# Row strips of fp32 for the rotated q and k, and logits in pairs of heads, in a gated cross-attention layer on eight cores

## The chip, the cores and the metric

The kernel runs on the 8 cores of one Trainium2 chip. Each core computes one of the 8 samples of the batch, so there is no traffic between cores. The metric is the device time of the slowest core in microseconds (us). A core has TensorE (PE, matrix products, with weight loads as PEld), VectorE (DVE), ScalarE (ACT), GpSimd (POOL) and SyncE (SP, which issues DMAs), which run at the same time and wait for each other on semaphores.

## The reference

For each sample x has 256 tokens of 512 values, the context 256 tokens of 256 values. One gated layer of cross-attention and one gated feed-forward follow each other:

```python
q = rope((layernorm(x) @ Wq).reshape(256, 32, 16), pos)       # 32 heads of depth 16
k, v = split(ctx @ Wkv);  k = rope(k, pos)
w = softmax(q @ k.T / 4)                                       # per head, 256 x 256
x = x + tanh(g_xattn) * ((w @ v) @ Wout + bout)
# the feed-forward: gate and up (1408 x 512), down (512 x 1408), rows of weights and of activations
# rounded to fp8 (e4m3) by their own largest magnitude, silu(gate) * up
x = x + tanh(g_ffn) * quantised_ffn(layernorm(x))
```


## The kernel before

The program is written by hand in the order of each engine, with semaphores. Its stages on a core:

- **Front.** x, the context and the projections are loaded; DVE normalises x, PE turns it and projects q and k in two halves of heads (`project`, L1032), then v (L1058) and the bias of the output (L1123). DVE rotates each half (`rope`, L753 to L765) into `rotated`, whose 128 rows are (pair of the depth, head), not heads.
- **Stacks.** For logits each head needs its depth on rows. The kernel writes every rotated value as a sum of three bf16 parts (ACT L568 and L573, DVE L775, POOL or DVE `third_part` L494 and L779). SP saves the parts to a scratch in DRAM (`save`, L397) and reads them back with the heads on the free axis (`fan_out`, L404), into `k_stack` and `q_stack`: 6 terms of 16 rows, 96 rows of bf16. A product over 96 rows is then the sum of the six largest cross products of the parts.
- **Heads.** 32 heads in 34 slots s. PE computes logits (L1067) of head s into one of two banks, DVE their maxima per token (L814). Two slots later PE computes the transposed logits (L1079), adds the negated maxima as products with an identity (L1081), and ACT takes the exponential (L613) into `pT`. For every four heads (a quad) PE multiplies by v (`values`, L1095, four heads on four column strips, fp32), ACT copies, PE turns, DVE divides by the sums (L820, L823), and at the end PE projects.
- **Weights beside the heads.** The 15 units of feed-forward weights (11 of gate and up, 4 of down) are gathered (POOL L457) or loaded (SP L389), reduced (DVE L698), scaled (L702, L707, L708), rounded to fp8 steps (ACT L543, POOL L489 or DVE L713, DVE L720, POOL L481), turned by PE (L1016) and copied by ACT (L551). Tables of slots say when each unit gets each step, and each engine does the steps of slot s behind its work for head s:

```python
MAX_AT = [-8, -5, 0, 3, 6, 8, 10, 13, 17, 20, 22, 26, 28, 32, 39]
INVERT_AT = [-7, 0, 1, 4, 7, 9, 12, 16, 18, 22, 24, 27, 32, 33, 40]
SCALE_AT = [-7, 0, 1, 5, 8, 9, 13, 16, 18, 22, 25, 27, 33, 33, 40]
STEP_AT = [-6, 2, 2, 8, 10, 14, 16, 10, 22, 21, 27, 22, 35, 37, 41]
SUM_AT = [-5, 2, 4, 8, 10, 14, 17, 18, 22, 23, 29, 32, 36, 39, 42]
TURN_AT = [1, 7, 9, 11, 16, 19, 20, 22, 25, 28, 33, 36, 36, 50, 52]
POOL_FLOORS = [2, 4, 5, 7, 9, 11]
```

  The first seven units, the ninth, tenth, twelfth and thirteenth are of gate and up (`gu_rows`), the others of down (`d_rows`). On DVE a slot is: inversions, the maximum of head s, every fourth slot (10, 14, ...) the division of a quad, then factors, floors (those not in `POOL_FLOORS`), reductions, and sums; a unit of gate and up has its second sum one slot later.
- **Behind the heads** come the output projection, the second layer norm and the feed-forward (L1192, L1214).

## Time and profile before

| | us |
|---|---|
| median of 3 runs (lowest, highest) | 180.03 (179.9, 180.87) |
| the profiled execution | 180.98 |
| its span on the slowest core (7) | 179.4 |
| spans of the other cores | 172.4 to 178.1 |

| engine | busy us | share of the span |
|---|---|---|
| PE | 117.8 | 66% |
| PEld | 78.2 | 44% |
| DVE | 142.6 | 79% |
| ACT | 83.1 | 46% |
| POOL | 92.8 | 52% |

Busy times are sums over the whole span and say little by themselves, since the stages have different limits. A view by stretches tells which engine is full in which stage; a view of waits tells what an engine stood for; the timeline gives the single instructions, with the idle time ahead of them and its releaser in brackets. PEclk is the granted clock of TensorE as a share of 2.4 GHz; in the trace it is at 1.2 or at 2.4 GHz at any moment. An fp32 matrix product appears as two records.

### The profile page before, as it was taken

To read this page: it belongs to the slowest core of one execution; us is meant where nothing else is said; L and a number is where in the kernel's file an instruction comes from. 1 tells how busy PE (TensorE), PEld (TensorE's weight loads), DVE (VectorE), ACT (ScalarE), POOL (GpSimd) and SP (SyncE) were. 2 spreads that over 40 slices of the span, in tenths; PEclk is the share of its full clock that TensorE was granted. 3 is DMA by queue.
4 is the path that set the end of the run, shared out by engine and by line. 5 is a ranking of instruction groups with operands and counts; after the bars stand their busy time and mean duration, and the time that the engine had idled before them with its cause. 6 is when DMAs were issued, how large, how long until landed. Compare 5 with 4: busy or idle time off the path is not lost.

```text
span 179.4 us, 3030 instructions; the slowest of 8 cores (172.4 to 179.4 us)
## 1 busy us (share of the span) xinstructions
PE 117.8 (66%) x812; PEld 78.2 (44%) x812; DVE 142.6 (79%) x264; ACT 83.1 (46%) x134; POOL 92.8 (52%) x60
## 2 busy tenths in 40 slices
PE   4428999004589425959636867669983989634792
PEld 4416883003355304726424445543432943433362
DVE  1365889602999269999995999999699999999953
ACT  0036522500866607455461856959325825655110
POOL 2085223460297716945958696485317029957500
PEclk9957999655857995586955799995799699999579
DMA  3888589797789950316305500000004600000003
GB/s 80 185 263 243 180 127 261 156 182 228 170 170 160 316 231 2 119 33 246 119 0 208 234 2 2 4 0 0 0 0 137 251 0 0 0 0 4 4 0 117
DMA packets 9706, 19.88 MB, mean 111 GB/s; under 512 B 1470, under 2 KB 4952, under 8 KB 9305
## 3 DMA queue, kind: packets, MB, share of 16 engines
q1 hardware_dynamic: 7545, 13.00, 28.1%
q0 software_dynamic: 1584, 5.77, 10.5%
q10 hardware_dynamic: 560, 0.92, 2.2%
q8 instruction: 7, 0.11, 0.3%
q14 instruction: 10, 0.08, 0.2%
HBM read 17.57 MB, written 2.11 MB: 110 GB/s over the span
## 4 chain that ended last, share of the span: by engine, by line
PE 23%; issue 21%; DMA 19%; DVE 17%; POOL 11%; ACT 4%; SPq 3%; DVEq 1%; POOLq 0%; ACTq 0%
POOL w_q L481 7%; DMA gu_rows<-in_w_gu,idx_sb 6%; DMA k_scratch<-pT 5%; DMA q_stack<-q_scratch 5%; PE ps L1192 4%; DMA idx_sb<-in_down_idx 4%; PE ps L1214 3%; PE ps L1025 3%; DVE negmax L814 3%; PE ps L1095 2%; DVE w_amax L698 2%; DVE gu_rows L720 2%; PE ps L1016 2%; SPq L404 2%; POOL h L489 2%
## 5 line engine op out<-in xcount | busy, mean ns | idle before, releaser
L814 DVE TENSOR_REDUCE negmax<-ps 128x2 bf16<-128x512 f32 x32 | 21.5, 681 | 11.4 <-PE ps L1067 11.4
L1067 PE MATMUL ps<-k_stack,q_stack 96*128 96x256 bf16 x64 | 15.3, 333 | 18.5 <-DMA q_stack<-q_scratch 11.8
L613 ACT ACTIVATE pT<-ps 128x512 f32<-128x512 f32 x32 | 18.9, 597 | 13.1 <-PE ps L1081 12.8
L481 POOL TENSOR_TENSOR w_q<-gu_rows,w_step 128x1024 bf16<-128x1024 f32 x7 | 17.7, 2529 | 13.1 <-DVE gu_rows L720 13.1
L1079 PE MATMUL ps<-q_stack,k_stack 96*128 96x256 bf16 x64 | 20.2, 329 | 2.3 <-ACT pT L613 2.3
L1016 PE MATMUL ps<-ident_bf,w_q 128*128 128x128 bf16 x132 | 12.0, 242 | 13.4 <-POOL w_q L481 8.1
L1081 PE MATMUL ps<-ident_bf,negmax 128*128 128x128 bf16 x128 | 20.3, 255 | 0.0
L457 POOL DMA_INDIRECT gu_rows<-in_w_gu,idx_sb x11 | 11.3, 1031 | 13.0 <-DMA idx_sb<-in_down_idx 7.2
L698 DVE TENSOR_REDUCE w_amax<-gu_rows 128x2 f32<-128x1024 f32 x11 | 13.3, 1212 | 5.1 <-DMA gu_rows<-in_w_gu,idx_sb 5.0
L1016 PEld LDWEIGHTS ps<-ident_bf,w_q 128*128 128x128 bf16 x132 | 9.3, 108 | 17.8 <-issue 17.5
L1081 PEld LDWEIGHTS ps<-ident_bf,negmax 128*128 128x128 bf16 x128 | 15.0, 117 | 3.0
L720 DVE SCALAR_TENSOR_TENSOR gu_rows<-gu_rows,w_factor,w_step 128x512 f32<-128x512 f32 x14 | 15.9, 1138 | 0.2
L1067 PEld LDWEIGHTS ps<-k_stack,q_stack 96*128 96x128 bf16 x64 | 5.6, 112 | 24.0 <-issue 23.6
L543 ACT ACTIVATE w_step<-gu_rows,w_shifted 128x512 f32<-128x512 f32 x14 | 9.3, 714 | 14.2 <-DVE w_factor L708 14.2
L1025 PE MATMUL ps<-ident 128*128 128x128 f32 x76 | 12.3, 332 | 4.2 <-POOL ident_bf L449 2.3
L489 POOL TENSOR_SCALAR h<-h 128x1024 f32<-128x1024 f32 x3 | 8.7, 2906 | 11.6 <-ACT h L543 11.6
L1025 PEld LDWEIGHTS ps<-ident 128*128 128x128 f32 x76 | 11.7, 245 | 4.3 <-issue 4.3
L481 POOL TENSOR_TENSOR w_q<-gu_rows,h 128x1024 bf16<-128x1024 f32 x4 | 9.9, 2464 | 5.6 <-DVE gu_rows L720 5.3
L1192 PE MATMUL ps<-guT,hT 128*128 128x512 bf16 (+1 forms) x48 | 10.2, 361 | 2.4 <-DVE k_stack L906 1.4
L551 ACT COPY guT<-ps 128x1024 bf16<-128x1024 bf16 x11 | 11.1, 1006 | 1.2 <-PE ps L1016 1.2
L1095 PE MATMUL ps<-pT,v_aug 128*17 128x256 f32 x128 | 11.1, 477 | 0.7 <-ACT pT L613 0.7
L489 POOL TENSOR_SCALAR w_step<-w_step 128x1024 f32<-128x1024 f32 (+1 forms) x3 | 9.3, 3102 | 2.4 <-ACT w_step L543 2.4
(127 smaller groups left out, 277.9 us busy)
## 6 DMA issues: line engine op xcount, KB each, us to landing
k_stack<-k_scratch SPq DMA_DIRECT2D x12, 128.0 KB, 3.8
q_stack<-q_scratch SPq DMA_DIRECT2D x12, 128.0 KB, 7.0
d_rows<-in_w_down SPq DMA_DIRECT2D x2, 704.0 KB
rope_space<-in_w_down SPq DMA_DIRECT2D x2, 704.0 KB, 4.7
wq_sb<-in_wq SPq DMA_DIRECT2D x1, 1024.0 KB
wout_sb<-in_wout SPq DMA_DIRECT2D x1, 1024.0 KB, 12.9
k_scratch<-pT SPq DMA_DIRECT2D x6, 128.0 KB, 6.1
q_scratch<-pT SPq DMA_DIRECT2D x6, 128.0 KB, 3.5
```

What stands on the lines that cost most here:

```text
L481: nc.gpsimd.tensor_tensor(unit_cols(u, w_q), unit_rows(u).rearrange("p w d -> p (w d)"), unit_steps(u), ALU.subtract).then_inc(w_quant, 1)
L489: nc.gpsimd.tensor_scalar(step, step, STEP_FLOOR, None, ALU.max).then_inc(w_floored_pool, 1)
L613: nc.scalar.activation(pT[:, head % (2 * QUAD)], ps[:, T_BANK + head % 2].rearrange("p (k n) -> p k n", n=N), ACT.Exp, scale=HD ** -0.5).t ...
L698: nc.vector.tensor_reduce(unit_numbers(u, w_amax), unit_rows(u), AX.X, ALU.max, apply_absolute_value=True).then_inc(w_max, 1)
L720: nc.vector.scalar_tensor_tensor(out=rows[:, w, :], in0=rows[:, w, :], scalar=unit_numbers(u, w_factor)[:, w:w + 1], in1=step[:, w * cols: ...
L814: nc.vector.tensor_reduce(negmax[:, s % QUAD], ps[:, S_BANK + s % 2].rearrange("p (t n) -> p t n", n=N), AX.X, ALU.max, negate=True).then_ ...
L1016: mm = nc.tensor.transpose(ps[:, turn_bank(u, n)].bitcast(BF16)[:, b * P:(b + 1) * P], q[:, (b0 + b) * P:(b0 + b + 1) * P], ident_bf[:])
L1025: nc.tensor.matmul(ps[:, bank, 0:P], ident[:], ident[:], start=True, stop=True)
L1067: mm = nc.tensor.matmul(ps[:, S_BANK + head % 2, t * N:(t + 1) * N], stack["q"][0:ROWS, head, t * P:(t + 1) * P], stack["k"][0:ROWS, head, ...
L1079: nc.tensor.matmul(cols, stack["k"][0:ROWS, head, kt * P:(kt + 1) * P], stack["q"][0:ROWS, head, :], start=True, stop=False)
L1081: mm = nc.tensor.matmul(cols[:, t * P:(t + 1) * P], negmax[:, head % QUAD, t:t + 1].broadcast_to([P, P]), ident_bf[:], start=False, stop=( ...
L1192: mm = nc.tensor.matmul(ps_dst[:, lo:lo + cols], hT[:, t, k, :], guT[:, first + k, lo:lo + cols], start=(k == 0), stop=(k == DK - 1))
```

## The change

The stacks hold the rotated fp32 values themselves. `rotated` gets another order of rows (strip, pair of the depth, slot), by another order of the columns of Wq and Wkv on the host and of the rates, so that the rows of one strip hold the heads with head % 4 equal to the strip. SP then fills each half of a stack with eight moves from SBUF to SBUF (`fill_stack`), without DRAM. A head lies on 16 rows at the start of one of four strips of 32 rows, in slot head // 4. All splitting into bf16 parts goes, and with it three instructions on POOL (their waits stay ahead of two gathers), eight on ACT and five on DVE. PE takes two heads at once: logits of heads s and s + 1 in even slots, token block by token block, each head on its own strip and in its own bank; the transposed logits and the corrections of the two heads s - 2 and s - 1 behind them. The corrections are two products of 256 columns for a head where there were four of 128.

```diff
-        rope_space = sb("rope_space", [P, 3, TILES, N])
+        rope_space = sb("rope_space", [P, 4, TILES, N])
         rotated = {"k": rope_space[:, 0], "q": rope_space[:, 1]}
-        stack = {c: sb(c + "_stack", [P, H, N], BF16) for c in "qk"}
+        stack_space = {c: sb(c + "_stack", [P, QT * I]) for c in "qk"}
+        stack = {c: stack_space[c][:, 0:QUADS * N].rearrange("p (s n) -> p s n", n=N) for c in "qk"}
...
+            def fill_stack(c, half):
+                sp.wait_ge(roped[c], 4 * half + 4)
+                for g in range(QUAD):
+                    for m in range(2):
+                        dst = stack[c][g * STRIP + m * HALF:g * STRIP + (m + 1) * HALF, half * SLOTS:(half + 1) * SLOTS]
+                        sp.dma_start(dst, rotated[c][g * STRIP:(g + 1) * STRIP, 2 * half + m]).then_inc(stacked[c][half], 16)
             for half in range(HALVES):
-                save("k", half, 0)
...
-                fan_out("q", half, 2)
+                fill_stack("k", half)
+                fill_stack("q", half)
...
-            third_part("k", 0)
+            pool.wait_ge(roped["k"], 4)
             gather(2)
-            third_part("k", 1)
+            pool.wait_ge(roped["q"], 4)
             gather(3)
             quantise(0)
-            third_part("q", 1)
...
-                if head < 2 * QUAD:
-                    parts_here = {0: saved["k"][0], 1: saved["k"][1], 3: saved["q"][0], 4: saved["q"][1]}.get(head, [])
-                    for done in parts_here:
-                        act.wait_ge(done, 16)
-                else:
+                if head >= 2 * QUAD:
                     act.wait_ge(pv_done, head // QUAD - 1)
...
+            def logits(first):
+                if first >= 2:
+                    pe.wait_ge(max_done, first)
+                else:
+                    pe.wait_ge(roped["k"], 4 * HALVES - 1)
                 for t in range(QT):
-                    mm = nc.tensor.matmul(ps[:, S_BANK + head % 2, t * N:(t + 1) * N], stack["q"][0:ROWS, head, t * P:(t + 1) * P],
-                                          stack["k"][0:ROWS, head, :], start=True, stop=True)
-                mm.then_inc(s_full, 1)
+                    for head in (first, first + 1):
+                        mm = nc.tensor.matmul(ps[:, S_BANK + head % 2, t * N:(t + 1) * N], head_rows("q", head)[:, t * P:(t + 1) * P],
+                                              head_rows("k", head), start=True, stop=True)
+                        if t == QT - 1:
+                            mm.then_inc(s_full, 1)
+            def exponents(first):
+                pe.wait_ge(max_done, first + 2)
+                if first >= 2:
+                    pe.wait_ge(exp_done, first)
...
                 for kt in range(QT):
+                    for head in (first, first + 1):
+                        nc.tensor.matmul(ps[:, T_BANK + head % 2, kt * N:(kt + 1) * N], head_rows("k", head)[:, kt * P:(kt + 1) * P],
+                                         head_rows("q", head), start=(kt == 0), stop=False)
+                for head in (first, first + 1):
+                    rows = ps[:, T_BANK + head % 2].rearrange("p (k n) -> p k n", n=N)
                     for t in range(QT):
+                        mm = nc.tensor.matmul(rows[:, :, t * P:(t + 1) * P], negmax[:, head % QUAD, t:t + 1].broadcast_to([P, P]),
+                                              ident_bf[:].unsqueeze(1).broadcast_to([P, QT, P]), start=False, stop=(t == QT - 1))
+                    mm.then_inc(st_full, 1)
...
-                    logits(s)
-                if LAG <= s < H + LAG:
+                    if s % 2 == 0:
+                        logits(s)
+                if LAG <= s < H + LAG and s % 2 == 0:
                     exponents(s - LAG)
```

Here `head_rows(c, head)` is `stack[c][g * 32:g * 32 + 16, head // 4]` with g = head % 4.

The program of PE from the bias (L1123 before, L1070 after) on. Before, L1067 are logits, L1016 weight transposes, L1079 and L1081 transposed logits and corrections:

```order
L1123 MATMUL ps<-bout_sb,ones 128x512
L1067 MATMUL ps<-k_stack,q_stack 128x256 x4
L1016 MATMUL ps<-ident_bf,w_q 128x128 x8
L1067 MATMUL ps<-k_stack,q_stack 128x256 x2
L1079 MATMUL ps<-q_stack,k_stack 128x256
L1081 MATMUL ps<-ident_bf,negmax 128x128 x2
L1079 MATMUL ps<-q_stack,k_stack 128x256
L1081 MATMUL ps<-ident_bf,negmax 128x128 x2
L1067 MATMUL ps<-k_stack,q_stack 128x256 x2
L1079 MATMUL ps<-q_stack,k_stack 128x256
L1081 MATMUL ps<-ident_bf,negmax 128x128 x2
```

After, the same are L1007, L946, L1023 and L1028:

```order
L1070 MATMUL ps<-bout_sb,ones 128x512
L1007 MATMUL ps<-k_stack,q_stack 128x256 x4
L946 MATMUL ps<-ident_bf,w_q 128x128 x8
L1007 MATMUL ps<-k_stack,q_stack 128x256 x4
L1023 MATMUL ps<-q_stack,k_stack 128x256 x4
L1028 MATMUL ps<-ident_bf,negmax 128x2x128 x4
L1007 MATMUL ps<-k_stack,q_stack 128x256 x4
L1023 MATMUL ps<-q_stack,k_stack 128x256 x4
L1028 MATMUL ps<-ident_bf,negmax 128x2x128 x4
```

Logits of one head (two products) ahead of the exponents of another have become logits of two heads (four products) ahead of the exponents of two.

The queue of SP behind the loads, before (L397 saves a part, L404 fans one out):

```order
L386 DMA bout_sb<-in_bout 1x512
L397 DMA k_scratch<-pT 128x2x256 x2
L404 DMA k_stack<-k_scratch 16x4096 x3
L397 DMA k_scratch<-pT 128x2x256
L404 DMA k_stack<-k_scratch 16x4096 x2
L397 DMA q_scratch<-pT 128x2x256 x2
L404 DMA k_stack<-k_scratch 16x4096
L397 DMA q_scratch<-pT 128x2x256
L404 DMA q_stack<-q_scratch 16x4096 x6
```

And after (L388 is a move of `fill_stack`):

```order
L376 DMA bout_sb<-in_bout 1x512
L388 DMA k_stack<-rope_space 8x4x256 x8
L388 DMA q_stack<-rope_space 8x4x256 x8
L388 DMA k_stack<-rope_space 8x4x256 x8
L388 DMA q_stack<-rope_space 8x4x256 x8
L379 DMA d_rows<-in_w_down 128x1408
```

36 transfers of 128 KB through DRAM, with waits for saves between them, have become 32 of 32 KB within SBUF that wait for nothing but the rotations.

## Rows read from the trace of the kernel before

**Rows 1.** By stretch: from:to, length, each engine's busy us, then as named ahead.

```profile
core 7: us, PE busy (x) PEld busy (x) DVE busy (x) ACT busy (x) POOL busy (x), PEclk, DMA share, GB/s
19.00:31.00 12.00, 12.00 (x46) 8.13 (x44) 10.58 (x21) 4.83 (x8) 3.36 (x4) 1.00 0.78 171
31.00:42.90 11.90, 0.06 (x1) 0.03 (x1) 3.44 (x6) 2.31 (x5) 5.59 (x4) 0.57 0.92 201
43.60:54.00 10.40, 7.55 (x54) 5.29 (x56) 10.19 (x17) 7.04 (x10) 5.48 (x2) 0.66 0.83 171
54.00:65.00 11.00, 7.40 (x82) 4.51 (x74) 5.94 (x14) 6.00 (x10) 7.12 (x4) 0.89 0.99 271
65.00:119.50 54.50, 36.66 (x331) 25.21 (x332) 51.31 (x83) 31.19 (x51) 36.61 (x16) 0.78 0.24 83
```

**Rows 2.** Timeline of the front: start us, us, engine, line, operation [idle before it].

```profile
22.96 3.62 PE L1032 MATMUL ps<-token_cols,wq_sb 128*128 128x256 f32 x16
...
22.96 0.69 DVE L765 TENSOR_TENSOR rope_space<-rope_space 128x512 f32<-128x512 f32 x1
...
29.94 1.12 PE L1123 MATMUL ps<-bout_sb,ones 1*128 1x512 f32 x2
...
31.95 2.62 SPq L404 DMA_DIRECT2D q_stack<-q_scratch  x6
...
42.90 1.01 PE L1067 MATMUL ps<-k_stack,q_stack 96*128 96x256 bf16 x4 [11.84 <-DMA q_stack<-q_scratch]
```

**Rows 3.** Maxima (L814) on cores 6 and 7: ns min/median/max, first and last start.

```profile
core 6 of [0, 1, 2, 3, 4, 5, 6, 7], span 172.4 us
...
L814 DVE TENSOR_REDUCE negmax<-ps x32: 665/681/693, 39.3 to 114.0; 128x2 bf16<-128x512 f32 x32
...
core 7 of [0, 1, 2, 3, 4, 5, 6, 7], span 179.4 us
...
L814 DVE TENSOR_REDUCE negmax<-ps x32: 665/681/693, 43.6 to 118.8; 128x2 bf16<-128x512 f32 x32
```

**Rows 4.** Fan-outs (L404).

```profile
DMA to landing us min/median/max: 2.8/5.1/8.3
```

**Rows 5.** Waits from 43 to 126 us: total us, times, longest.

```profile
DVE negmax L814 <- PE ps L1067: 11.4, 3, 9.2
...
PE ps L1016 <- POOL w_q L481: 5.4, 4, 2.0
...
DVE w_amax L698 <- DMA gu_rows<-in_w_gu,idx_sb: 5.0, 1, 5.0
```

**Rows 6.** Timeline of single products, as in group 2.

```profile
90.08 0.67 DVE L814 TENSOR_REDUCE negmax<-ps 128x2 bf16<-128x512 f32 x1
...
90.89 0.59 PE L1067 MATMUL ps<-k_stack,q_stack 96*128 96x256 bf16 x2 [2.38 <-DVE negmax L814]
...
109.81 1.06 PE L1095 MATMUL ps<-pT,v_aug 128*17 128x256 f32 x16
...
110.80 0.39 PE L1067 MATMUL ps<-k_stack,q_stack 96*128 96x256 bf16 x2
...
113.93 0.61 PE L1016 MATMUL ps<-ident_bf,w_q 128*128 128x128 bf16 x8
...
114.37 0.39 PE L1067 MATMUL ps<-k_stack,q_stack 96*128 96x256 bf16 x2
...
115.05 0.38 PE L1067 MATMUL ps<-k_stack,q_stack 96*128 96x256 bf16 x2
```

**Rows 7.** DVE's weight work: ns min/median/max, first and last start.

```profile
L698 DVE TENSOR_REDUCE w_amax<-gu_rows x11: 1203/1211/1222, 18.7 to 114.4; 128x2 f32<-128x1024 f32 x11
...
L707 DVE TENSOR_SCALAR w_shifted<-w_inverse x15: 138/158/2352, 20.7 to 133.5; 128x2 f32<-128x2 f32 x11, 128x1 f32<-128x1 f32 x4
...
L713 DVE TENSOR_SCALAR w_step<-w_step x8: 681/884/2531, 27.2 to 145.8; 128x1024 f32<-128x1024 f32 x5, 128x1408 f32<-128x1408 f32 x3
...
L720 DVE SCALAR_TENSOR_TENSOR gu_rows<-gu_rows,w_factor,w_step x14: 736/746/3235, 32.4 to 127.5; 128x512 f32<-128x512 f32 x14
```

More of the change, by code:

```diff
@@ L118 @@
 CHUNKS = [(lo, min(512, I - lo)) for lo in range(0, I, 512)]
-def terms_of(terms, part):
-    return [t for t, of in enumerate(terms) if of == part]
 def at(slots, s):
@@ L213, in space @@
             return [flat[:, n * cols:(n + 1) * cols] for n in range(names)]
-        stack_space = {c: stack[c][:].rearrange("p h n -> p (h n)").bitcast(F32) for c in "qk"}
         gate_sb = space(stack_space["q"], QT, I)
@@ L273, in flamingo_layer @@
         roped = {c: sem(c + "_roped") for c in "qk"}
-        split = {c: [sem(f"{c}_split{half}") for half in range(HALVES)] for c in "qk"}
-        saved = {c: [[sem(f"{c}_saved{half}{part}") for part in range(PARTS)] for half in range(HALVES)] for c in "qk"}
         stacked = {c: [sem(f"{c}_stacked{half}") for half in range(HALVES)] for c in "qk"}
@@ L1280 @@
     }
[L1282 removed]
+    axis = pair_of_row() // (HALF // 2)
     in_maps = []
```

103 lines of the change are left out of this document (19 added, 84 removed).

## The prediction

> **What bounds the kernel now.** I read the cores first, then the engines by stage, then the waits of one stage, and last the single instructions. The profiled execution took 180.98 us: a span of 179.4 us on core 7 and 1.6 us around it. The median of the runs is 180.03 us, so what comes out against the profile is lowered by 0.95 us at the end.
>
> By stage [rows 1]: from 19 to 31 us PE is busy without a gap (12.00 of 12.00 us). From 31 to 42.9 us it does nothing (0.06 us), and DVE has only 3.44 us of work. From 43.6 to 119.5 us the heads run, and DVE is the engine at its limit: 10.19 of 10.4 us, then 5.94 of 11 us with DMA at 0.99, then 51.31 of 54.5 us, while PE has 36.66 us. After the last head come 60 us of output projection and feed-forward, which the diff doesn't touch.
>
> The hole is one wait: PE's first logits wait 11.84 us for q's stack [rows 2], the end of a chain of splitting, saving and fanning out. Is a later start a later end? Cores 6 and 7 answer it [rows 3]. The first maximum starts at 39.3 us on core 6 and at 43.6 us on core 7, the last at 114.0 and 118.8 us, the spans are 172.4 and 179.4 us. The heads take 74.7 and 75.2 us: what the start loses, the end loses too, and no less. So an earlier first logit counts in full, unless the heads themselves become slower. That is the whole question.
>
> **The front: what goes.** Gone are eight casts on ACT, four first rests and a third part on DVE, three third parts on POOL, 12 saves and 24 fan-outs. All fall into a stretch where PE had the longest work (12.00 us against 10.58 on DVE) or into the hole itself. In their place SP issues 8 moves of 32 KB for each of four fills. Half 0 of q is the late one: its rope sum ends at 22.96 + 0.69 = 23.65 us [rows 2]. The diff takes a first rest out ahead of it, but the rope waits for PE's projection anyway, so I leave it there. Six issues took 2.62 us, 0.44 each, so eight take 3.5 us: 27.1 us. From issue to landing the old fan-outs took between 2.8 and 8.3 us [rows 4], behind their own 128 KB neighbours: 29.9 to 35.4 us. PE is done with the bias at 29.94 + 1.12 = 31.06 us. By the short landing PE is the later one; the old middle of 5.1 us would make it 32.2. I take the short one plus 0.5 us, since gathers still share the engines. The first maximum then starts 1.15 us after the first product (below), at 32.2 us instead of 43.6 [rows 3]: **-11.4 us, with the 0.5 as +0.5** (bounds -11.4 and -7.2). DVE is ready by then too: from 19 us until the first maximum it has 10.58 + 3.44 = 14.0 us of work [rows 1], now five instructions less, which ends near 31 us with the waits for PE's projection (last half of q at 22.96 + 3.62 = 26.6 us [rows 2]).
>
> **The load of DMA behind it.** Half 1 of the stacks was fanned out just ahead of w_down, wout and a gather, and DVE waited 5.0 us for that gather [rows 5]. Now 0.5 MB in short moves ran long before. w_down, wout and the gather remain (2.2 MB, 8 us at the 271 GB/s of [rows 1]). I take half of the wait: **-2.5 us** (bounds 0 and -5.0).
>
> **The price: products in fp32.** A bf16 product of 256 columns takes one record 0.11 us after the last: a head's logits, exponents and corrections run in 0.68 us at 2.4 GHz (starts at 114.37 and, next head, 115.05 [rows 6]), at 1.2 GHz in twice that. An fp32 product of 256 columns has two records of (3.62 - 0.16) / 16 = 0.216 us [rows 2]. Depth saves nothing: the bias product has depth 1 and takes 0.56 us a record for 512 columns, with its lag [rows 2]. So logits of a pair are 8 records: 1.73 us in a row, or 0.86 us if the two strips run side by side. No row shows row strips; the nearest are the values, which lie on four column strips. Their 16 fp32 records end in 1.06 us, a lag of 0.16 aside 0.9 us or four rounds of 0.22 [rows 6]. I take side by side, by that row. Going from one layout of strips to another costs something: after the values the next logits start 0.07 us before the modelled end (110.80 against 110.87), after full-array transposes 0.17 us before it (114.37 against 114.54), so 0.1 us a change, twice a pair [rows 6]. The Trainium skill, TensorEngine Tiling (Array Packing), Key Properties, says that tiles run independently of each other but that a change of the tiling mode drains the engine, and the second half speaks against this change; the two starts above agree with it, and it asks for no more than they do.
>
> A pair then costs PE, at 2.4 GHz, 2 x 0.86 for logits and exponents, 0.43 for four corrections of 256 columns, 0.2 for the changes: 2.35 us against 1.36. The rest of the stage (eight groups of values at 1.06, 90 transposes at 0.06, turns and projection some 4 us) is 1.1 us a pair. 3.5 us stand against DVE's (10.19 + 5.94 + 51.31) / 16 = 4.2 us [rows 1]: PE stays the lesser load. But **the wait changes its place**. A pair fills both banks of logits, so the next pair's logits can only start when both maxima of this pair are done. Before, one head's logits ran while the other head was reduced. Now DVE, after the second maximum, has only the weight work of that odd slot to fill the time until the new logits stand. That time is 0.14 (DVE's maximum ends at 90.75, PE starts at 90.89 [rows 6]), 0.1 for the change, 0.86, the lag 0.16 and 0.15 until DVE starts: **1.4 us** at 2.4 GHz, 2.3 us at 1.2.
>
> The work in the odd slots comes from the tables of slots with the times of [rows 7]. A reduction is 1.21 us (1.6 for a unit of w_down, by its columns), factors 2 x 0.16, a floor 0.69 or 0.88, a sum 0.75 (1.7), an inversion about as long as a factor. For slots 1, 3, ..., 29 that is 0.3, 2.1, 1.05, 0, 1.05, 0.9, 1.9, 0.9, 2.1, 0, 0.16, 1.66, 0.3, 1.2, 1.7. Taken from 1.4 us where it is less, 8.1 us stay open over the 15 pairs; from 2.3 us, 19.2 us. The granted clock of the stage is 0.78 [rows 1], with idle stretches ahead of the low parts; PE gets two fifths more to do, so I weight 80 to 20: 10.3 us. The waits for logits after the start, 11.4 - 9.2 = 2.2 us [rows 5], are in it: +8.1. DVE's sums last up to 3.2 us beside POOL [rows 7], which lengthens some covers: **+7.5 us** (bounds +4 and +17).
>
> One more: PE stands behind POOL and ACT at the weight transposes, 5.4 us for POOL alone [rows 5]. Before, DVE had a head in hand while that lasted; now the pair behind it is what DVE waits for. Six of the first ten transposes sit in odd slots, right ahead of the next logits, but weight data comes with more slack when DVE idles: **+2 us** (bounds 0 and +5.4).
>
> **Sum:** -11.4 + 0.5 - 2.5 + 7.5 + 2 = -3.9, so 177.1 us against the profile and, less 0.95, **176 us**. The likeliest case's own range is 171 to 180.
>
> What a page adds, in a sentence of its own: by the Trainium skill, TensorE: Matmul & The Clock Gate, Part 3, four row tiles of bf16 reached 3.07 times the speed of one, so a pair would by that be somewhat short of 2 times; as an estimate that is 0.1 us more for the logits of a pair and 1.5 us in all, which the range holds.
>
> **Rivals.**
> 1. *The strips run one after the other* (slower). The 8 records of a pair's logits take 1.73 us at 2.4 GHz, the place is again DVE's wait after the second maximum: 0.14 + 0.1 + 1.73 + 0.16 + 0.15 = 2.3 us, 19.2 us open. PE's pair becomes 3.46 + 0.43 + 0.2 + 1.1 = 5.2 us, over DVE's 4.2, which adds some 6 us where DVE has little in the even slot. -11.4 + 0.5 - 2.5 + 19.2 + 6 - 2.2 = +9.6: 190 us. It decides from about 1.4 us for the logits of a pair on. For it: no row has row strips, and every strip needs weight loads of 128 columns. Against it: transposes of 128 columns follow each other at 0.06 us and the column strips overlap fully.
> 2. *The pairs eat the gain* (about no change). The low clock stays as frequent as now (a mean of 0.78 is 56 of 100 at the full level: 0.56 x 8.1 + 0.44 x 19.2 - 2.2 = +10.8) and +3 of the transposes' waits come through: -11.4 + 0.5 - 2.5 + 13.8 = +0.4, so 180.4 us. For it: both sums come from a schedule laid for single heads.
> 3. *The covers hold better* (170 us or less): the landing is short, the gather's 5 us go, DVE's waits take what POOL's contention cost.
> 4. *PE stays at 1.2 GHz through the heads* (slower): a pair takes 2 x 3.5 = 7 us, 16 of them 112 us against 75.2: +36.8 - 13.4, near 203 us. For it: no row shows the clock beside row strips. Against it: beside the column strips of the values the rows at 109.81 and 114.37 run at the full level [rows 6].
>
> **How the numbers follow.** The forecast 0.57, rival 1 0.15, rival 2 0.15, rival 3 0.08, rival 4 0.05. Faster by over 0.5% means under 179.1 us (half a per cent is about what a measurement of this kernel can tell from none): 0.54 of the forecast, 0.08 of rival 3 and 0.02 of rival 2 make 0.64. Within half a per cent are 0.10 (0.08 of rival 2, 0.02 of the forecast). Slower are 0.26: rivals 1 and 4 (0.20), 0.05 of rival 2, 0.01 of the forecast. The range of 170 to 184 us leaves out rivals 1 and 4 and a part of 3.
>
> **What would show it.** The first logits at 31 to 32 us, with PE or the last move as their releaser; the records of two heads starting within 0.02 us of each other and a round each 0.22 us; DVE's waits for logits at 8 to 12 us spread over many pairs, longest at the slots without work (7, 19, 21); the heads taking 79 to 83 us from first to last maximum; the granted clock of that stage above 0.85; the wait for the gather gone or under 3 us; the last 60 us as before. Starts of a pair's records 0.2 us apart would mean rival 1, a clock of 0.5 rival 4. First logits after 34 us would mean that the moves land late.

## The result: slower, and not faster as forecast

| | before | after |
|---|---|---|
| median of the runs, us | 179.97 (178.49 to 180.87) | 186.16 (185.69 to 187.3) |
| ratio, 95% interval | | 1.034 (1.026 to 1.043) |
| profiled execution, us | 180.98 | 186.23 |
| span of the slowest core, us | 179.4 (core 7) | 184.7 (core 0) |

The forecast was 176 us in a range of 170 to 184. The time lies above the range. In some executions the cores of one die run slower than those of the other: the medians and ranges here are of all executions, the ratios and intervals of the undisturbed ones alone.

Where the 5.3 us between the two spans came from can be read at three points of each core: the start of the first maximum of a head, the end of the last, and the end of the span. The maxima of after (L744 is what L814 was) stand in this answer by tile, for core 0 (ns min/median/max, first and last start):

```profile
L744 DVE TENSOR_REDUCE negmax<-ps x32: 662/690/692, 34.6 to 122.1; 128x2 bf16<-128x512 f32 x32
```

Against the rows of core 7 before [rows 3] the first maximum comes 9.0 us earlier (34.6 for 43.6). The last one ends at 122.8 for 119.5. So the heads take 88.2 us for 75.9, which is 12.3 us more, and what is behind them takes 61.9 for 59.9 us. -9.0 + 12.3 + 2.0 = +5.3 us. So that no single core decides, the table below gives the same for every kernel of this study, as the median over its eight cores, worked out from the traces: the first maximum's start, the time from there to the end of the last maximum ("heads"), the rest, the granted clock of TensorE in the heads, and how long VectorE is busy in them.

| kernel | time, us | first maximum | heads | rest | clock in heads | DVE busy in heads |
|---|---|---|---|---|---|---|
| before | 180.0 | 42.6 | 75.6 | 58.3 | 0.75 | 67.4 |
| after | 186.2 | 33.9 | 85.9 | 60.2 | 0.66 | 63.4 |
| before_pair | 180.8 | 42.9 | 77.0 | 57.7 | 0.76 | 67.7 |
| fp32_single | 208.0 | 33.7 | 104.7 | 62.9 | 0.55 | 60.4 |
| bf16_pair | 171.0 | 33.0 | 76.6 | 58.0 | 0.66 | 69.0 |
| bf16_single | 172.1 | 32.9 | 75.0 | 59.8 | 0.64 | 67.7 |
| max2 | 179.9 | 34.6 | 79.7 | 59.3 | 0.70 | 63.4 |
| warm8 | 209.9 | 34.2 | 113.3 | 59.2 | 0.65 | 60.0 |
| fp32_fullrows | 188.7 | 35.4 | 91.7 | 59.0 | 0.95 | 63.3 |
| bf16_fullrows | 175.7 | 34.1 | 79.9 | 57.8 | 0.76 | 69.2 |
| split | 180.7 | 36.0 | 82.8 | 59.7 | 0.65 | 66.7 |
| split_max2 | 179.2 | 36.1 | 78.7 | 60.8 | 0.67 | 67.0 |
| bf16_max2 | 168.8 | 33.3 | 73.0 | 59.2 | 0.68 | 65.2 |
| bf16_max2_queues | 167.7 | 32.1 | 71.8 | 59.5 | 0.70 | 66.5 |

By the medians: the start gains 8.7 us, the heads lose 10.3, the rest loses 1.9. That is 3.5 us for the median core, where the slowest cores differ by 5.3 us. The time is that of the slowest core, so two kernels can differ by some us more or less in their times than in these columns; heads are compared with heads below. The cores of warm8 fall into two groups: six have 0.65 and 113 us in the heads, cores 0 and 3 have 0.72 and 105.

**The front of after**, from the timeline of core 0 (start us, us, engine, line, operation, [idle before it]):

```profile
22.81 1.89 PE L962 MATMUL ps<-ctx_sb,wkv_sb 128*128 128x256 f32 x8
...
24.94 0.69 DVE L711 TENSOR_TENSOR rope_space<-rope_space 128x512 f32<-128x512 f32 x1
25.71 5.67 SPq L388 DMA_DIRECT2D q_stack<-rope_space  x8
...
31.52 1.12 PE L1070 MATMUL ps<-bout_sb,ones 1*128 1x512 f32 x2
33.38 1.13 PE L1007 MATMUL ps<-k_stack,q_stack 16*128 16x256 f32 x8 [0.74 <-DMA q_stack<-rope_space]
34.59 0.69 DVE L744 TENSOR_REDUCE negmax<-ps 128x2 bf16<-128x512 f32 x1 [1.65 <-PE ps L1007]
```

The hole of 11.84 us [rows 2] has shrunk to 0.74 us (0.74 to 1.86 on the eight cores, median 1.0). The move issues cost more than was assumed: eight take 5.67 us, 0.71 each, against 0.44 for the fan-outs of [rows 2]. The first pair's eight records at full clock take 1.13 us.

**The heads of after**, by stretch on core 0, and the waits of its whole span:

```profile
core 0: us, PE busy (x) PEld busy (x) DVE busy (x) ACT busy (x) POOL busy (x), PEclk, DMA share, GB/s
43.00:54.00 11.00, 10.12 (x64) 6.03 (x62) 7.90 (x13) 4.78 (x9) 6.68 (x4) 0.50 0.66 213
54.00:65.00 11.00, 7.81 (x65) 4.98 (x66) 7.38 (x15) 6.01 (x10) 5.39 (x3) 0.66 0.14 49
65.00:122.80 57.80, 46.19 (x359) 28.05 (x353) 40.93 (x72) 28.62 (x47) 34.77 (x15) 0.68 0.24 75
69.00:78.50 9.50, 9.50 (x58) 5.04 (x50) 6.17 (x12) 4.67 (x8) 4.75 (x3) 0.50 0.31 71
95.00:105.00 10.00, 8.68 (x67) 5.17 (x71) 6.66 (x14) 5.13 (x9) 5.41 (x3) 0.50 0.51 192
```

```profile
engine line waited for: us in total, times, longest us
DVE negmax L744 <- PE ps L1007: 26.2, 15, 3.1
```

VectorE was at its limit in these stretches before, with 51.31 of 54.5 us in the long one [rows 1]; now it has 40.93 of 57.8. It waits for logits in 15 places, 26.2 us in all. That includes 1.65 us at the start, so 24.5 us lie inside the heads, where before it was 2.2 us [rows 5]. In the first stretch TensorE is nearly full, 10.12 of 11 us, and the granted clock there is 0.50, that is, 1.2 GHz without a break. From 69 to 78.5 us it is busy without a gap (9.50 of 9.50 us) and still at 0.50, so idle time is not what holds the clock down there. Over the heads the clock is 0.66 for 0.75. On the other side the gather's wait of 5.0 us [rows 5] is gone and VectorE's own work has become 4 to 5 us shorter (62.2 us on this core, where core 7 before had 67.4). That is why 22 us more of waits cost only 10 to 12 us.

How the strips run is seen in two more pieces of the same timeline, one at either level of the clock:

```profile
42.65 2.08 PE L1007 MATMUL ps<-k_stack,q_stack 16*128 16x256 f32 x8 [1.60 <-DVE negmax L744]
...
44.87 0.69 DVE L744 TENSOR_REDUCE negmax<-ps 128x2 bf16<-128x512 f32 x1 [0.50 <-PE ps L1007]
...
104.56 0.64 PE L1007 MATMUL ps<-k_stack,q_stack 16*128 16x256 f32 x2
104.59 0.64 PE L1023 MATMUL ps<-q_stack,k_stack 16*128 16x256 f32 x2
104.99 0.64 PE L1007 MATMUL ps<-k_stack,q_stack 16*128 16x256 f32 x2
105.02 0.64 PE L1023 MATMUL ps<-q_stack,k_stack 16*128 16x256 f32 x2
...
110.21 0.38 PE L1007 MATMUL ps<-k_stack,q_stack 16*128 16x256 f32 x2
110.24 0.38 PE L1023 MATMUL ps<-q_stack,k_stack 16*128 16x256 f32 x2
110.42 0.38 PE L1007 MATMUL ps<-k_stack,q_stack 16*128 16x256 f32 x2
110.45 0.38 PE L1023 MATMUL ps<-q_stack,k_stack 16*128 16x256 f32 x2
...
114.14 0.69 DVE L744 TENSOR_REDUCE negmax<-ps 128x2 bf16<-128x512 f32 x1
...
116.25 0.69 DVE L744 TENSOR_REDUCE negmax<-ps 128x2 bf16<-128x512 f32 x1 [0.48 <-PE ps L1007]
```

Logits (L1007) of two heads and exponents (L1023) of two others start within 0.03 us of each other: four strips side by side, a round of four every 0.43 us at 104.56 and every 0.21 us at 110.21. So the strips do all that was hoped of them, and at the low clock each round takes twice as long. At 42.65 the price of that is seen: the maximum before ended at 42.50 us, the next starts at 44.87, 2.37 us from maximum to maximum. At full clock it is 1.42 us (114.83 to 116.25). VectorE's weight work fills a part of either.

That is the time when nothing else stands ahead of the logits on TensorE. At several of the longest waits something does:

```profile
94.43 0.68 DVE L744 TENSOR_REDUCE negmax<-ps 128x2 bf16<-128x512 f32 x1
...
95.12 1.01 PE L946 MATMUL ps<-ident_bf,w_q 128*128 128x128 bf16 x8 [0.94 <-ACT guT L519]
96.06 0.80 PE L1007 MATMUL ps<-k_stack,q_stack 16*128 16x256 f32 x2
...
98.31 0.69 DVE L744 TENSOR_REDUCE negmax<-ps 128x2 bf16<-128x512 f32 x1 [3.12 <-PE ps L1007]
```

The second maximum ends at 95.11 us and frees the banks, but eight weight transposes (L946) come first, and the logits start at 96.06. VectorE stands for 3.12 us.

### The profile page after: what moved, and what is told of

Its sections match the earlier page's. It is cut to its first block, busy times and chain, and to the rows that moved or that the text cites. A ratio compares the mean times of both kernels' runs of the same rounds, so it can differ in the third digit from the quotient of the medians.

```text
span 184.7 us, 3048 instructions; the slowest of 8 cores (175.9 to 184.7 us)
## 1 busy us (share of the span) xinstructions
PE 142.0 (77%) x876; PEld 91.3 (49%) x876; DVE 131.8 (71%) x259; ACT 79.1 (43%) x126; POOL 88.7 (48%) x57
## 4 chain that ended last, share of the span: by engine, by line
PE 47%; DVE 21%; issue 20%; DMA 5%; SPq 3%; ACT 2%; DVEq 1%; ACTq 0%
PE ps L1007 12%; PE ps L1023 6%; PE ps L1042 5%; PE ps L1028 4%; PE ps L1140 4%; PE ps L955 4%; DVE negmax L744 4%; DMA x_sb<-in_x 3%; PE ps L946 3%; PE ps L962 3%; SPq L388 3%; PE ps L1075 2%; DVE w_amax L644 2%; DMA q_stack<-rope_space 1%; DVE gu_rows L666 1%
## 5 line engine op out<-in xcount | busy, mean ns | idle before, releaser
L744 DVE TENSOR_REDUCE negmax<-ps 128x2 bf16<-128x512 f32 x32 | 21.8, 685 | 26.2 <-PE ps L1007 26.2
L1007 PE MATMUL ps<-k_stack,q_stack 16*128 16x256 f32 x128 | 27.7, 568 | 14.3 <-DVE negmax L744 13.5
L1023 PE MATMUL ps<-q_stack,k_stack 16*128 16x256 f32 x128 | 28.9, 589 | 0.0
L1007 PEld LDWEIGHTS ps<-k_stack,q_stack 16*128 16x128 f32 x128 | 16.9, 271 | 19.7 <-issue 18.8
L946 PE MATMUL ps<-ident_bf,w_q 128*128 128x128 bf16 x132 | 13.8, 266 | 9.5 <-ACT guT L519 4.9
L955 PE MATMUL ps<-ident 128*128 128x128 f32 x76 | 15.9, 400 | 4.2 <-POOL ident_bf L423 2.3
L946 PEld LDWEIGHTS ps<-ident_bf,w_q 128*128 128x128 bf16 x132 | 10.8, 120 | 16.9 <-issue 16.5
L1023 PEld LDWEIGHTS ps<-q_stack,k_stack 16*128 16x128 f32 x128 | 17.6, 282 | 1.1 <-issue 0.3
L955 PEld LDWEIGHTS ps<-ident 128*128 128x128 f32 x76 | 15.2, 308 | 4.3 <-issue 4.3
L1028 PE MATMUL ps<-ident_bf,negmax 128*128 128x256 bf16 x64 | 14.6, 374 | 0.0
L1042 PE MATMUL ps<-pT,v_aug 128*17 128x256 f32 x128 | 13.4, 560 | 0.0
## 6 DMA issues: line engine op xcount, KB each, us to landing
wq_sb<-in_wq SPq DMA_DIRECT2D x1, 1024.0 KB, 11.4
```

Of the source, the lines that this page charges most:

```text
L744: nc.vector.tensor_reduce(negmax[:, s % QUAD], ps[:, S_BANK + s % 2].rearrange("p (t n) -> p t n", n=N), AX.X, ALU.max, negate=True).then_ ...
L946: mm = nc.tensor.transpose(ps[:, turn_bank(u, n)].bitcast(BF16)[:, b * P:(b + 1) * P], q[:, (b0 + b) * P:(b0 + b + 1) * P], ident_bf[:])
L955: nc.tensor.matmul(ps[:, bank, 0:P], ident[:], ident[:], start=True, stop=True)
L1007: mm = nc.tensor.matmul(ps[:, S_BANK + head % 2, t * N:(t + 1) * N], head_rows("q", head)[:, t * P:(t + 1) * P], head_rows("k", head), sta ...
L1023: nc.tensor.matmul(ps[:, T_BANK + head % 2, kt * N:(kt + 1) * N], head_rows("k", head)[:, kt * P:(kt + 1) * P], head_rows("q", head), star ...
L1028: mm = nc.tensor.matmul(rows[:, :, t * P:(t + 1) * P], negmax[:, head % QUAD, t:t + 1].broadcast_to([P, P]), ident_bf[:].unsqueeze(1).broa ...
```

## The experiments

Two questions. Which part of the change costs: the order in pairs, the strips, or fp32? And why is TensorE's clock low, and is that what the loss is made of?

### One part at a time: fp32_single, bf16_pair, bf16_single, before_pair

fp32_single puts the order of single heads back:

```diff
-                    for head in (first, first + 1):
-                        mm = nc.tensor.matmul(... head_rows("q", head)[:, t * P:(t + 1) * P], head_rows("k", head), ...)
+                    mm = nc.tensor.matmul(... head_rows("q", head)[:, t * P:(t + 1) * P], head_rows("k", head), ...)
...
-                    if s % 2 == 0:
-                        logits(s)
+                    logits(s)
```

> The changed kernel with its fp32 strips and its fills, but with one head at a time on PE (logits of s, exponents of s - 2), as before the change. Theory A, the pair is what costs (DVE waits after the second maximum, 26.2 us in 15 waits on the slowest core): with single heads DVE's waits for logits fall under 8 us, the heads (first to last maximum) take 76 to 80 us instead of 88.2, the time is near 177 us. Theory B, fp32 work of PE at a low granted clock (0.64 in the heads against 0.78 before) is what costs: a head alone has 8 fp32 records that overlap worse than a pair's 16, so PE becomes the bound, the heads take over 92 us and the time is 190 us or more. Theory C, both in equal parts: 183 to 188 us.

Measured: 207.97 us (205.47 to 209.15), ratio to before 1.152 (1.138 to 1.165), as theory B had it. Pairs are worth 22 us to the fp32 products. Without them VectorE waits for logits in 26 places, and TensorE never leaves 1.2 GHz on the slowest core:

```profile
core 7: us, PE busy (x) PEld busy (x) DVE busy (x) ACT busy (x) POOL busy (x), PEclk, DMA share, GB/s
34.00:139.00 105.00, 102.02 (x500) 55.23 (x501) 58.67 (x106) 44.26 (x69) 49.93 (x23) 0.50 0.24 77
```

bf16_pair keeps strips, moves and pairs, and lets the last sum of the rotation write bf16, so the stacks and products are bf16:

```diff
-                nc.vector.tensor_tensor(y, y, z, ALU.add).then_inc(roped[c], 1)
+                nc.vector.tensor_tensor(rounded[c][:, 2 * half:2 * half + 2], y, z, ALU.add).then_inc(roped[c], 1)
...
-                        sp.dma_start(dst, rotated[c][g * STRIP:(g + 1) * STRIP, 2 * half + m]) ...
+                        sp.dma_start(dst, rounded[c][g * STRIP:(g + 1) * STRIP, 2 * half + m]) ...
```

> The changed kernel, pairs and strips kept, but the rotated values are rounded to bf16 by the rope sum and the stacks hold that alone: the two lower parts of q and k are left out, so a product has one record of 256 columns where fp32 has two of twice the time. Theory A (the pair): each wait after a second maximum is only shorter by the shorter logits, 4 records against 8: DVE still waits for logits at least 12 us, time 177 to 182 us. Theory B (fp32 work at a low clock): DVE waits 3 to 8 us, heads 76 to 79 us, time 171 to 175 us.

Measured: 170.98 us (170.6 to 175.0), ratio 0.951 (0.943 to 0.959), as theory B had it. Against after this is 15 us. bf16_single is the same with the order of single heads:

> Both undone on the new front: bf16 of one part (the lower parts of q and k are left out) and single heads. What the front alone is worth: the heads should take what they took before or less (75 us, less up to 5 us of the wait for a gather), the first maximum comes at 33 to 35 us as in the changed kernel, so 168 to 172 us. If it stays over 175 us the gain of the front doesn't reach the end and something behind it (gathers, POOL) takes it back.

Measured: 172.09 us (171.54 to 172.27), ratio 0.959 (0.951 to 0.967). Both have the front of after (first maximum at 33 us) and the heads of before (76.6 and 75.0 us for 75.6). So moves and strips by themselves bring the whole gain at the front, over 9 us, and cost at most 1 us in the heads. The waits of bf16_pair, slowest core, and its heads:

```profile
DVE negmax L746 <- PE ps L1009: 6.6, 7, 1.8
```

```profile
core 1: us, PE busy (x) PEld busy (x) DVE busy (x) ACT busy (x) POOL busy (x), PEclk, DMA share, GB/s
33.00:109.70 76.70, 49.03 (x383) 23.37 (x382) 68.56 (x109) 43.63 (x69) 50.91 (x23) 0.66 0.33 104
```

The clock is 0.66, that of after, and yet it costs next to nothing: 49.03 us of TensorE lie beside 68.56 us of VectorE. In this kernel the low clock is a loss only where TensorE's work is long enough to be waited for.

before_pair goes the other way, the kernel before with its six-term stacks, its front, and the order in pairs:

```diff
-            def logits(head):
-                if head >= 2:
-                    pe.wait_ge(max_done, head - 1)
+            def logits(first):
+                if first >= 2:
+                    pe.wait_ge(max_done, first)
```

> The kernel before with the order of the changed one alone: logits and exponents are issued in pairs of heads, from the stacks of six bf16 terms as before. In the bf16 runs pairs were 1.1 us faster than single heads (170.98 against 172.09). If pairing itself is free, 178.5 to 180.5 us; if pairs expose the second maximum as the prediction had it, +4 us or more, 183 us or more.

Measured: 180.77 us (179.49 to 181.7), ratio 1.007 (1.002 to 1.012). A little outside what was expected for free: pairing costs that kernel about 1.2 us, and its heads take 77.0 us for 75.6.

### The wait behind the second maximum: max2

The pair's two maxima are taken one after the other on VectorE, and the weight work of both slots stands behind them, where TensorE is at the next logits:

```diff
-                if s < H:
-                    dve.wait_ge(s_full, s + 1)
-                    ...
+                if s < H and s % 2 == 0:
+                    for head in (s, s + 1):
+                        dve.wait_ge(s_full, head + 1)
+                        ...
```

> The changed kernel with one edit on DVE: the two maxima of a pair are taken one after the other, and the weight work of both slots comes behind them, so that two slots of weight work (2.9 us on average) instead of the odd one stand beside the next pair's logits. Theory A (what costs is that only the odd slot covers a pair's logits): DVE's waits for logits fall from 26.2 to under 12 us, the heads from 88 to 77 to 80 us, time 174 to 179 us. Theory B (PE is the bound in the heads at its low clock, so the wait is there wherever DVE stands): waits stay over 18 us, time within 2 us of 186.

Measured: 179.87 us (177.76 to 181.84; its runs spread too far for an interval). 6.3 us less than after, about the time of before. On the slowest core:

```profile
DVE negmax L744 <- PE ps L1007: 18.0, 9, 3.7
```

The waits behind the maximum are real and a part of them can be covered with work that is there anyway. Some three fifths of what the heads lost come back (79.7 us for 85.9, where before had 75.6). 18.0 us still wait in nine places, so theory A's 12 was not reached and the time is just above its range: TensorE's work at the low clock holds a part, as theory B had it. The clock rose a little as well, from 0.66 to 0.70, so not all of the gain need be the better cover.

### Is it the clock? warm8, fp32_fullrows, bf16_fullrows

warm8 adds work of the whole array where TensorE waits for the maximum:

```diff
+                for n in range(8):
+                    nc.tensor.matmul(ps[:, T_BANK + n % 2] ..., ident_bf[:], ident_bf[:].unsqueeze(1).broadcast_to([P, QT, P]), start=True, stop=True)
                 pe.wait_ge(max_done, first + 2)
```

> The changed kernel with eight more bf16 products of the whole array (128 rows, 256 columns) for each pair of heads, issued into the T banks while TensorE waits for the second maximum of the pair; nothing is left out. Theory A (the loss in the heads is TensorE's clock: 0.66 of full speed there against 0.75 before): the added products keep the engine busy in its waits, the granted clock in the heads rises to 0.85 or more, a pair's products take 1.1 us rather than 2.1 us, and the time falls from 186 to about 176 us. Rival B (the loss is the amount of fp32 work, whatever the clock): the added products lie on the path between maximum and exponents; 16 pairs at 0.9 us (full clock) to 1.7 us (1.2 GHz) give 195 to 210 us.

Measured: 209.86 us (208.59 to 210.75). Theory A fell. The clock in the heads is 0.65 on six cores and 0.72 on two, where the cores of after have 0.64 to 0.70; 0.85 was expected. The added products (L1019 below) lie on the path, as the rival had it: the heads take 113.3 us on the six cores and 105.1 on the two, against the 85.9 of after, 1.7 and 1.2 us for each of 16 pairs. From the timeline of core 0, one of the two with the higher clock, and its heads:

```profile
68.56 2.06 PE L1007 MATMUL ps<-k_stack,q_stack 16*128 16x256 f32 x8
70.56 1.89 PE L1019 MATMUL ps<-ident_bf 128*128 128x256 bf16 x8
72.37 2.08 PE L1024 MATMUL ps<-q_stack,k_stack 16*128 16x256 f32 x8
```

```profile
core 0: us, PE busy (x) PEld busy (x) DVE busy (x) ACT busy (x) POOL busy (x), PEclk, DMA share, GB/s
34.00:139.20 105.20, 95.14 (x616) 56.20 (x617) 59.35 (x112) 42.84 (x68) 51.29 (x24) 0.72 0.25 77
```

TensorE is busy for 95.14 of 105.20 us here and still has stretches at 1.2 GHz, in which the added products themselves take 1.89 us. A busy share near the top did not bring the full clock as long as strip products stood among the rest.

fp32_fullrows takes the strips away and leaves the rest but for the clearing of the stacks at the start. Each product reads all 128 rows, so it computes the sum over a slot's four heads and its output is not the reference's:

```diff
-                return stack[c][g * STRIP:g * STRIP + HD, slot]
+                return stack[c][:, slot]
```

> The changed kernel, but every product of the heads takes all 128 rows of the stack (cleared first by GpSimd) instead of one strip of 16: it computes the sum over four heads instead of one head, so the output is not the reference's. Nothing lies side by side any more, so at full clock a pair's logits should take about 2.2 us instead of the 1.13 us that the trace of the changed kernel shows. Theory A (strips are what lowers the clock: a strip uses a part of the array): the clock in the heads rises to 0.85 or more, so a pair costs about what it costs now at 1.2 GHz (2.08 us) and the time is 185 to 192 us. Rival B (the clock stays at about 0.66 whatever the rows): a pair takes 3 to 4 us, 1.5 us more in each of two places of 16 pairs, and the time is 215 us or more.

Measured: 188.7 us (187.29 to 189.29), ratio to before 1.046 (1.038 to 1.054). The clock rose from 0.66 to 0.95. On core 3:

```profile
85.83 1.95 PE L1011 MATMUL ps<-k_stack,q_stack 128*128 128x256 f32 x8
87.61 1.89 PE L1027 MATMUL ps<-q_stack,k_stack 128*128 128x256 f32 x8
```

```profile
core 3: us, PE busy (x) PEld busy (x) DVE busy (x) ACT busy (x) POOL busy (x), PEclk, DMA share, GB/s
35.40:126.40 91.00, 78.55 (x489) 61.05 (x488) 61.41 (x107) 42.45 (x68) 48.68 (x22) 0.94 0.28 88
```

These lines are the heart of the case. Eight fp32 records one after the other over the whole array take 1.95 us at 2.4 GHz. A pair's eight on two strips take 2.08 us at 1.2 GHz (42.65 above). What a pair gains by lying side by side, it loses by the clock. Where logits and exponents of two pairs meet on four strips, as at 104.56, the strips are ahead. By the medians of the cores that keeps the heads of after 5.8 us shorter (85.9 for 91.7); the times of the two kernels differ by 2.5 us.

bf16_fullrows is the same edit in bf16_pair, again sums over four heads:

> The run bf16_pair with products that take all 128 rows of the stack (cleared first) instead of strips of 16: it computes sums over four heads, so the output is not the reference's. The same step in fp32 brought the granted clock in the heads from 0.66 to 0.95. If it is the strips that keep the clock down, it rises to 0.9 or more here as well, and since one bf16 product of full rows at full clock takes what two side by side take at 1.2 GHz, the time stays within 2 us of bf16_pair's 171 us or falls by the faster negmax, value and turning products to 166 to 169 us. If it was the longer fp32 passes that raised the clock, it stays at 0.66 to 0.75 and the time is 172 us or more.

Measured: 175.73 us (174.61 to 177.97; no interval). The clock rose from 0.66 to 0.76, the level of before, and not to 0.9; the median time rose by 4.7 us, and the heads take 79.9 us for 76.6. Neither branch of the expectation held as written: strips do lower the clock in bf16 too, and the length of the products counts beside it, since full rows give 0.95 in fp32 and 0.76 in bf16. For bf16 products at this load, strips at the low clock are the better choice.

### Cheaper products of nearly the same precision: split, split_max2

Each rotated value is written as a high and a low bf16 part, side by side in the same rows of the stack (the same eight moves of the same bytes), and a product is three bf16 products of one strip. The product of the two low parts is left out.

```diff
+            SPLIT = ((0, 0), (0, 1), (1, 0))
...
-                    for head in (first, first + 1):
-                        ... head_rows("q", head)[:, t * P:(t + 1) * P], head_rows("k", head), start=True, stop=True)
+                    for (x, y), head in ((xy, head) for xy in SPLIT for head in (first, first + 1)):
+                        ... head_rows("q", head)[:, x, t * P:(t + 1) * P], head_rows("k", head)[:, y], start=(x + y == 0), stop=(x == 1))
```

> The changed kernel with each rotated value as two bf16 parts (the value rounded, and the rest, rounded) side by side in the same stack rows of the same 1 KB, and each product as three bf16 products of one strip (high by high, high by low, low by high) instead of one fp32 product; pairs, strips and moves stay. What is left out is the product of the two low parts and what lies below the second part. Theory A (the heads are bound by what a strip product costs TensorE at the low clock): bf16_pair shows a pair's four products in about 0.65 us against 2.0 us of fp32, three times that is 1.3 to 1.9 us, so the gain lies between nothing and the 15 us of bf16_pair: 175 to 181 us, plus some 1 us at the front for the two added steps per half. Rival B (three products cost what one fp32 product does): 186 to 188 us.

Measured: 180.67 us (179.12 to 184.26), ratio to before 1.001 (0.997 to 1.006): no difference from before, 5.5 us better than after. The front pays 2.1 us for the two steps (first maximum at 36.0 for 33.9), the heads gain 3.1. For the median core that leaves a gain of 1.5 us (178.5 for 180.0 us); the rest is that the slowest core of after lies further behind its median.

> The run split with the two maxima of a pair taken one after the other and the weight work of both slots behind them. That order gave back 6.3 us in the fp32 kernel and 2.2 us in the bf16 one. Theory A: something between, 3 to 5 us under split, 171 to 177 us, which would beat the kernel before. Rival B (as in split): 180 to 182 us.

Measured: 179.22 us (176.88 to 180.29), beside a before of 180.99 (179.09 to 183.13). The ranges overlap and there is no interval, so it is not shown to be faster than before. The 3 to 5 us under split did not come. The medians lie 1.5 us apart, and the ranges of these two overlap too.

### A version that beats both: bf16_max2, bf16_max2_queues

> The run bf16_pair (stacks of rotated values rounded to bf16 once, so logits of lower precision) with the two maxima of a pair taken one after the other and the weight work of both slots behind them. In the fp32 kernel this order gave back 6.3 us (186.2 to 179.9). If what it gives back is the wait behind the second maximum, there is 6.6 us of such waits left in bf16_pair and it gives 2 to 4 us: 167 to 169 us. If VectorE's own work is now what bounds the heads, nothing: 171 us.

Measured: 168.8 us (168.4 to 169.96), ratio 0.939 (0.932 to 0.946). 2.2 us under bf16_pair, as the first branch had it.

In bf16_max2_queues ScalarE's queue issues half of the late moves:

```diff
-                for g in range(QUAD):
+                for g in range(2 if (c, half) == ("q", 0) else QUAD):
...
+            act.wait_ge(roped["q"], 4)
+            for g in (2, 3):
+                for m in range(2):
+                    nc.scalar.dma_start(stack["q"][g * STRIP + m * HALF:g * STRIP + (m + 1) * HALF, 0:SLOTS],
+                                        rounded["q"][g * STRIP:(g + 1) * STRIP, m]).then_inc(stacked["q"][0], 16)
```

> The run bf16_max2 (168.8 us; rotated values rounded to bf16 once) with the eight moves of q for the first half issued four from SyncE's queue and four from ScalarE's, which has nothing to do between 22 and 28 us. In the changed kernel eight moves take SyncE 5.7 us to issue, 0.71 us each, where the prediction had 0.44 us. Theory A (the first logits wait for the last of these moves to be issued): they are all issued 2.8 us earlier; the value projection, which ends about 1 us before the first logits, is then what the first logits follow, so the first maximum comes 1 to 1.5 us earlier than in bf16_max2 (33.3 us) and the time is 167 to 168 us. Rival B (the moves are bound by something both queues share): first maximum at 33 us or later, no change.

Measured: 167.73 us (166.07 to 168.68), ratio 0.937 (0.932 to 0.942). From core 4's timeline:

```profile
25.96 2.81 SPq L390 DMA_DIRECT2D q_stack<-rounded_space  x4
25.96 3.73 ACTq L551 DMA_DIRECT2D q_stack<-rounded_space  x4
...
31.76 1.12 PE L1077 MATMUL ps<-bout_sb,ones 1*128 1x512 f32 x2
31.98 0.59 ACT L558 COPY v_aug<-ps 128x512 f32<-128x512 f32 x1 [1.13 <-PE ps L995]
32.83 0.39 PE L1014 MATMUL ps<-k_stack,q_stack 16*128 16x256 bf16 x4
```

The eight moves are issued in 3.73 us rather than 5.67, and the first logits follow the bias product: seven of the eight cores have no wait for the stack left, where bf16_max2 had a median of 1.0 us. The first maximum comes at 32.1 us for 33.3, and the median of the runs is 1.1 us lower. The two medians were measured on different chips, so the traces bear this more than the times. This kernel rounds q and k to bf16 once, where before and after both carry about fp32 precision through the logits; whoever can't have that is left with before, or with split_max2 of about its time.

## Why the prediction was wrong, by its own steps

**The front: right in kind, some 2 us too large.** Predicted -11.4 + 0.5, measured -8.7 by the medians and -9.0 from core 7 to core 0. The step that missed is the issue of the moves: 0.44 us each was taken from fan-outs out of DRAM [rows 2], and a move from SBUF to SBUF took 0.71. The run with two queues shows the price of it, 1.2 us at the first maximum. The other us is no step of the change: core 7, from which the forecast was read, started its heads 1.0 us later than the median core of before (43.6 for 42.6). And on core 0 of after the rotation of q ended at 25.63 us for the 23.65 of core 7 and the bias at 32.64 for 31.06. The first logits came at 33.38 us, above the 31 to 32 and under the 34 of the text.

**"Is a later start a later end?": right.** bf16_pair and bf16_single have the heads of before and end 7 to 8 us earlier than the before measured beside them (178.78 us), for a start 9.6 us earlier. By the medians of the cores bf16_pair gives back 1.0 us in the heads and bf16_single 1.5 us behind them.

**The load of DMA: right that it goes.** The wait for the gather is gone in full on the slowest core (5.0 us, the far bound). VectorE's busy time in the heads fell by another 4.0 us (67.4 to 63.4), a gain that the text had only in rival 3, as "what POOL's contention cost". In bf16_pair, where VectorE idles little, it is 69.0 us, so the change does not bring this of itself; that it is contention with GpSimd was not tried.

**Strips side by side: right.** Four records within 0.03 us of each other and a round each 0.21 us at full clock, where 0.22 was written. The 1.4 us from maximum to maximum at 2.4 GHz were 2.3 us at 1.2 by the same sum, and the trace has 1.42 and 2.37 us. Rival 1 is refuted. The Trainium skill, TensorEngine Tiling (Array Packing), Key Properties, says that tiles run independently; this trace agrees, also for fp32.

**The wait behind the second maximum: this is the step that failed, and in it the weight of 80 to 20 for the full clock.** The text went upwards from 0.78 [rows 1], with the reason that "PE gets two fifths more to do", and wanted to see more than 0.85. The clock went down to 0.66. By the text's own sum the low clock throughout leaves 19.2 us open and the weighted one 10.3; before had 2.2 of such waits. Measured are 24.5. Of the 14.2 us that are missing, the weight makes 5.8 by the mean clock of core 0 (0.64 is 28 of 100 at the full level: 0.28 x 8.1 + 0.72 x 19.2 = 16.1), and at most 8.9, with the low clock throughout. The rest, 5 to 8 us, had no term in this place: the text's sum lets a pair's logits start 0.14 us behind the second maximum. On core 0 the logits of four pairs start 0.95 to 2.2 us behind it and those of two more 0.4 to 0.6 us, since TensorE is still at weight transposes (54.19, 96.06, 103.97 and 109.89 us), values (78.38 us), the output projection (in front of 109.89 us) or a turn (71.43 us). That makes them some 6 us late in all, for which the text had only the +2 of the weight transposes. What is left, some 2 us, stays open. The bound of +17 was that of the low clock and still too small. Rival 4 (203 us) had the right engine and the wrong extent: on core 0 the clock is 0.50 from 43 to 54 us and from 95 to 105 us, while other stretches run at full, as at 110.21 us. What it describes is nearly fp32_single: 208 us, with 0.50 from end to end of the heads on the slowest core. max2 shows from the other side that the place was right: with more cover behind the second maximum, and a clock of 0.70, the heads lose 4.1 us instead of 10.3.

That it is the strips that pull the clock down is shown: the same instructions in the same order over all rows ran at 0.95. What the reason "more work, so a higher clock" left out is what kind of work it is. fp32_fullrows with 78.55 us busy of 91.00 has 0.94, warm8 with 95.14 of 105.20 has 0.72, and fp32_single with 102.02 of 105.00 has 0.50. Which property of the strip products it is stays open: fp32_fullrows changed the rows read and the overlap at once. The Trainium skill, TensorE: Matmul & The Clock Gate, Part 1, says that the gate follows how busy the engine has been. Here the measurement decides: between these two runs the busier engine has the lower clock, so what kind of products keep it busy counts as well.

Nor is the clock alone the cause. bf16_pair has the same 0.66 and 171 us. By these runs the loss comes where both meet: fp32 records (two for each product, twice as long each as bf16's) and the low clock. No run had fp32 strips at the full clock, so how much of the loss would stay there, and whether 176 us would have come, is not shown.

**The weight transposes: +2, right in kind, the size near.** Of the 6 us by which logits came late on core 0, about 3 us are weight transposes between the second maximum and the logits of four pairs, as at 95.12 us. That is an estimate from the starts on one core; no run takes the transposes away.

**The rest behind the heads: +1.9 us, not in the prediction.** It had the last 60 us as before. They lie between 57.7 and 60.8 us in all kernels but fp32_single (62.9); bf16_pair with the same clock in the heads has 58.0. No run tests why.

## What to carry to other kernels

Row strips for short depths are worth their overlap only after the clock is paid. Here a pair's products lay two deep and ran at half the speed for most of the heads, so read the granted clock of the stretch that is waited for, with the new instructions in it, before counting on the overlap. In this kernel they were nearly free where VectorE was the bound and the products stayed short (bf16), and dear where the products got longer at the same time (fp32). And when work is issued in pairs, put the waiting engine's other work behind both results of the pair and not between them, and count what stands ahead of the next pair on the issuing engine.

## What was not expected of the hardware

- Four fp32 products of depth 16 on four row strips run fully side by side, a round each 0.21 us at 2.4 GHz and 0.43 us at 1.2 GHz.
- The granted clock in the heads was 0.66 beside strips in fp32 and in bf16, 0.95 and 0.76 with the same products over all 128 rows. Filling TensorE's waits with eight products of the whole array for each pair left it at 0.65 to 0.72. With fp32 strips TensorE was busy for 9.50 of 9.50 us at 1.2 GHz, and in fp32_single for 102.02 of 105.00 us.
- A move of 32 KB from SBUF to SBUF (8 partitions written) took SyncE's queue 0.71 us to issue, against 0.44 us for a fan-out of 128 KB from DRAM. Four of them on ScalarE's queue took 3.73 us beside SyncE's four in 2.81 us.
- VectorE's busy time for the same instructions in the heads was 60.4 us in fp32_single, where it waited for logits for 49.9 us, and 69.0 us in bf16_pair, where it waited for 6.6. No run shows why.
